# Sending parts of a layer's end to GpSimd and into idle slots, in a six-layer kernel

**Profile.** How to read it: one execution, slowest core, us unless ns; L and a number is a source line. 1 busy time by engine, 2 the same in 40 slices (tenths; PEclk the granted TensorE clock), 3 DMA queues, 4 the chain that set the end, 5 groups by cost and what they waited for, 6 DMA issues and landing times.

```text
span 1676.5 us, 38904 instructions
## 1 busy us (share of the span) xinstructions
PE 1451.7 (87%) x10269; PEld 1341.4 (80%) x10269; DVE 1312.8 (78%) x3982; ACT 1078.9 (64%) x2728; POOL 1061.9 (63%) x1680
## 2 busy tenths in 40 slices
PE   8799999889967999989759999685999992299996
PEld 8699999868856999988639999684888871199995
DVE  7789999779987888998877777544888984577774
ACT  4588888747735888867526676484777740066674
POOL 7528888676652244464668766641688987776665
PEclk9999999989976999999859999856989975599998
DMA  6111100390001111110312221131222201222210
GB/s 202 52 33 33 32 32 26 92 219 1 1 1 52 39 28 32 32 39 18 130 41 79 69 64 51 32 89 66 87 79 77 81 21 40 64 78 64 63 50 9
DMA packets 93273, 96.29 MB, mean 57 GB/s; under 512 B 12072, under 2 KB 75709, under 8 KB 92576
## 3 DMA queue, kind: packets, MB, share of 16 engines
q1 hardware_dynamic: 83168, 76.70, 16.0%
q0 software_dynamic: 9920, 17.35, 3.1%
HBM read 63.75 MB, written 33.78 MB: 58 GB/s over the span
## 4 chain that ended last, share of the span: by engine, by line
PE 70%; DVE 14%; POOL 6%; issue 5%; ACT 4%; DMA 1%; POOLq 0%; DVEq 0%; SPq 0%; ACTq 0%
PE banks L641 6%; PE banks L630 4%; PE banks L621 4%; PE banks L622 4%; PE banks L623 4%; PE banks L1262 3%; PE banks L1275 3%; PE banks L1264 3%; PE banks L1263 3%; PE banks L1276 3%; PE banks L1277 3%; PE banks L1302 3%; PE banks L1809 2%; PE banks L1810 2%; PE banks L642 2%
## 5 line engine op out<-in xcount | busy, mean ns | idle before, releaser
L1535 DVE TENSOR_TENSOR choice_hlo<-choice_h,choice_hhi 128x512 fp32r<-128x512 f32 x256 | 179.0, 740 | 26.8 <-ACT choice_hhi L1382 26.0
L1374 ACT ACTIVATE choice_h<-banks 128x512 f32<-128x512 f32 x256 | 152.5, 600 | 67.0 <-PE banks L1264 50.8
L912 DVE SCALAR_TENSOR_TENSOR top_h<-top_silu,top_xs,banks 128x176 f32<-128x176 f32 x364 | 128.5, 395 | 56.7 <-ACT top_silu L700 56.7
L948 POOL DMA_INDIRECT rt_rows<-X,top_slot x128 | 134.0, 1047 | 50.0 <-issue 35.6
L700 ACT ACTIVATE top_silu<-banks,top_xs 128x352 f32<-128x352 f32 x182 | 101.0, 555 | 88.6 <-PE banks L623 88.6
L1262 PE MATMUL banks<-choice_xin_hi,ec_w_hi 128*128 128x256 f32 x512 | 150.4, 294 | 4.8 <-ACT choice_xin_lo L1367 3.6
L1275 PE MATMUL banks<-choice_hhi,ec_w_hi 128*128 128x256 f32 x512 | 147.9, 289 | 4.9 <-DVE choice_hlo L1535 4.9
L1382 ACT ACTIVATE choice_hhi<-choice_h 128x512 fp32r<-128x512 f32 x256 | 146.5, 625 | 0.0
L1264 PE MATMUL banks<-choice_xin_hi,ec_w_lo 128*128 128x256 f32 x512 | 146.4, 286 | 0.0
L1263 PE MATMUL banks<-choice_xin_lo,ec_w_hi 128*128 128x256 f32 x512 | 146.4, 286 | 0.0
L1277 PE MATMUL banks<-choice_hhi,ec_w_lo 128*128 128x256 f32 x512 | 144.9, 283 | 0.0
(11 more groups left out here) (348 smaller groups left out, 5345.9 us busy)
## 6 DMA issues: line engine op xcount, KB each, us to landing
choice_token_row<-choice_tokens SPq DMA_DIRECT2D x64, 256.0 KB, 3.2
mlstm_run_row<-mlstm_run SPq DMA_DIRECT2D x32, 512.0 KB, 3.6
rt_rows<-rt_blank SPq DMA_DIRECT2D x2, 6188.0 KB, 36.5
top_xs<-rt_rows SPq DMA_DIRECT2D x182, 68.0 KB
X<-in_x SPq DMA_DIRECT2D x8, 512.0 KB, 7.0
ec_stage<-in_ec_w SPq DMA_DIRECT2D x2, 2048.0 KB
X<-rt_y SPq DMA_DIRECT2D x8, 512.0 KB, 6.8
rt_rows<-X,top_slot POOLq DMA_INDIRECT x128
```

The source lines that it names most:

```text
L1535: dve.tensor_tensor(flat(self.hlo), self.h[:, c, :], flat(self.hhi).bitcast(F32), ALU.subtract).then_inc(self.hlo_done, 1)
```

**Timings so far.**

| what | before |
|---|---|
| median of 3 runs | 1673.44 us (1667.56 to 1676.48) |
| profiled execution, its own time | 1678.24 us |
| span of the profiled execution | 1676.5 us |
| busy PE, DVE, ACT, POOL | 87%, 78%, 64%, 63% |
| chain of waits by engine | PE 70%, DVE 14%, POOL 6%, issue 5%, ACT 4% |
| `choice_token_row` load, from issue to landing | 3.2 us |
| second expert-choice layer's last expert matmuls | about 815 us |
| drain | up to about 854 us |
| first expert matmul of the top-2 layer | 879.24 us |

**Computes.**

```python
# expert choice (layers 1 and 3): per batch, each of 8 experts takes its 64 best tokens
probs_et = transpose(softmax(x @ gate_w), (0, 2, 1))
top_p, top_idx = top_k(probs_et, 64)
xin = take_along_axis(x, top_idx)                  # gather
y = gelu(xin @ w1) @ w2 * top_p                    # 128 -> 512 -> 128
out = zeros.at[b, top_idx].add(y)                  # scatter
# top-2 (layers 4 and 6): each token goes to its 2 best of 8 experts
topk_scores, topk_idx = top_k(x @ w_gate, 2)
gating = softmax(topk_scores)
hidden = silu(x @ w_g[e]) * (x @ w_u[e])           # 128 -> 176
y = sum over the two e of gating * (hidden @ w_d[e])
# order: choice, rwkv, choice, top2, mlstm, top2
x = x + 0.5 * choice(norm(x)); x = x + rwkv(norm(x)); x = x + 0.5 * choice(norm(x))
x = x + 0.5 * top2(norm(x));   x = x + mlstm(norm(x)); x = x + 0.5 * top2(norm(x))
```

**Change tried.** The one-hots of the scatter in the second expert-choice layer are made on GpSimd, not on VectorE. The low part of the mixed down weights (128x3584) is made on GpSimd, behind the choice layer's work there. Centring and splitting of the up weights, the splits of the down weights, and the page order, which ran at the drain's end or behind it, now stand in slots 66 to 74. Round 1 of the routing has one piece a slot in slots 46 to 56; the sends of round 0 have two DMAs in each of eight slots. The wait for the weights is split into one ahead of the first up matmul and one ahead of the first down matmul; SyncE waits for both.

```diff
-        self.pw = bk[0:4]
+        self.pw = (bk[0], bk[1], bk[3], bk[4])
...
+    CENTRE_AT = 66
+    DOWN_AT = (68, 70, 72)
+    ARRANGE_AT, SUMS_AT, TURN_AT = (70, 72, 74), 71, 73
+    CHOOSE_AT = (tuple(range(31, 42)), tuple(range(46, 57)), (62, 62, 63, 63, 64, 64, 64, 65, 65, 66, 66))
+    TANH_AT, RANK_AT = (35, 50, 64), (38, 53, 65)
+    PAGE_AT = ((42, 42, 43, 43, 44, 44), (57, 57, 58, 58, 59, 59), (67, 67, 67, 68, 68, 68))
+    SEND_AT = (tuple(range(45, 60, 2)), (61, 63, 65, 67), (71, 73, 75, 77))
+
...
-        return self.sh.banks[7 if not self.run and r < self.EARLY else 4]
+        return self.sh.banks[4 if self.run else 7 if r < self.EARLY else 6]
...
+        if inside(s - self.CENTRE_AT, E):
+            self.centre_up(pe, s - self.CENTRE_AT)
+        if s == self.SUMS_AT:
+            self.arrange_sums(pe)
+        if s == self.TURN_AT:
+            self.arrange_turn(pe)
...
+        if s == self.CENTRE_AT:
+            act.wait_ge(*self.w.idle)
+        if inside(s - self.CENTRE_AT, E):
+            self.up_hi(act, s - self.CENTRE_AT)
+        if s in self.DOWN_AT:
+            self.w.hi(act, self.DOWN_AT.index(s))
...
+        if s in self.ARRANGE_AT:
+            next(self.order, None)
+        if inside(s - self.CENTRE_AT - 1, E):
+            self.up_lo(dve, s - self.CENTRE_AT - 1)
+        if s - 1 in self.DOWN_AT[0:2]:
+            self.w.lo(dve, self.DOWN_AT.index(s - 1))
...
+    def centre_up(self, pe, e):
+        w = self.w
+        pe.wait_ge(w.up_in, w.GATES + 16)
+        need(pe, w.up_lo_done, e - 3)
+        pe.matmul(self.pw[e % 4][:, 0:self.UP], w.centre[:, :], w.up[:, e, :], start=True, stop=True).then_inc(w.centred, 1)
...
-        def centre_up(e):
-            pe.wait_ge(w.split.loaded, 16 * (w.split.loads + len(w.parts)))
-            need(pe, sh.weights_lo, w.ups_from() + e - 3 if e >= 4 else 0)
-            need(pe, self.score_kept, B if e == 2 else 0)
-            pe.matmul(self.pw[e % 4][:, 0:self.UP], w.centre[:, :], w.up[:, e, :], start=True, stop=True).then_inc(w.centred, 1)
-
-        if not self.run:
-            for e in range(E // 2):
-                centre_up(e)
-        self.arrange_sums(pe)
-        if not self.run:
-            for e in range(E // 2, E):
-                centre_up(e)
+        if self.run:
+            self.arrange_sums(pe)
+            self.arrange_turn(pe)
...
+            if not (self.run or i or u):
+                w.ready_up(pe)
...
+            self.w.lo(pool, 2)
...
-        self.w.split.once(sp, self.w.sync)
-        self.w.ready(sp)
+        if not self.run:
+            self.w.sync(sp)
+        self.w.ready_up(sp)
+        self.w.ready_down(sp)
...
+        for n in range(3):
+            if n == 2:
+                sp.wait_ge(*self.idle)
+            sp.dma_start(self.stage[n][:, :, :], self.sh.args[self.parts[n][2]]).then_inc(self.mixed_in if n == 2 else self.sh.weights_loaded, 16)
...
+    def hi(self, act, n):
+        if n == 2:
+            act.wait_ge(self.mixed_in, 16)
+        else:
+            act.wait_ge(self.sh.weights_loaded, self.LOADED + 32)
+        act.activation(self.parts[n][0], self.stage[n][:, :, :], ACT.Copy).then_inc(self.sh.weights_hi, 1)
+
+    def lo(self, eng, n):
+        hi, lo, _ = self.parts[n]
+        eng.wait_ge(self.sh.weights_hi, self.SPLIT + n + 1)
+        eng.tensor_tensor(lo, self.stage[n][:, :, :], hi.bitcast(F32), ALU.subtract).then_inc(
+            self.mixed_lo if n == 2 else self.sh.weights_lo, 1)
+
+    def ready_up(self, eng):
+        eng.wait_ge(self.up_lo_done, E)
+
+    def ready_down(self, eng):
+        eng.wait_ge(self.sh.weights_lo, self.SPLIT + 2)
+        eng.wait_ge(self.mixed_lo, 1)
...
+    def spread_tokens(self, eng, b, ub):
+
+        for n in range(EP):
+            at = self.slot_token[:, bass.ds(b - self.o, 1), n]
+            i = eng.tensor_scalar(self.spread[:, ub, n, :], self.sh.iota_tok[:, :], at, None, ALU.is_equal)
+        i.then_inc(self.spread_done, 1)
...
-                        self.after.w.split_parts(act)
...
-                if e % 2 and self.has(self.back(g, e)):
-                    spread(self.back(g, e), ((e - 1) // 2) % 2)
+                if e % 2 and self.has(self.back(g, e)) and self.after is None:
+                    need(dve, self.scattered, self.back(g, e) - 1)
+                    self.spread_tokens(dve, self.back(g, e), ((e - 1) // 2) % 2)
...
-                    if self.drain(g, e) == 4:
-                        self.after.w.split.rest(dve)
...
+                        need(pool, self.scattered, b - 1)
+                        self.spread_tokens(pool, b, ((e - 1) // 2) % 2)
```

More of the change, by code:

```diff
@@ L165, in __init__ @@
         self.x_done = self.sem("x_done")
-        self.gates_in = self.sem("gate_weights_in")
+        self.gates_in, self.centring = self.sem("gates_and_up_in"), self.sem("centring_steps")
         self.weights_loaded, self.weights_hi, self.weights_lo = (self.sem(f"weights_{n}") for n in ("loaded", "hi_done", "lo_done"))
@@ L442, in __init__ @@
         self.pu, self.ph, self.py, self.px = (sh.psum[:, 0:2, :], sh.psum[:, 2:4, :]), bk[4], bk[5:7], bk[7]
-        self.pw = bk[0:4]
+        self.pw = (bk[0], bk[1], bk[3], bk[4])
         s = lambda n: sh.sem(f"{tag}_{n}")
-        self.xT_ready, self.xT_done, self.scored = s("xT_ready"), s("xT_done"), s("late_scored")
         self.route, self.gap_done, self.tanh_done, self.score_kept = s("route_steps"), s("gap_done"), s("tanh_done"), s("score_kept")
@@ L448, in __init__ @@
         self.slot_done, self.sent, self.sent_last = s("slot_done"), s("sent"), s("sent_last_round")
-        self.arranged, self.pplace = s("page_order_steps"), bk[5]
+        self.arranged = s("page_order_steps")
         self.xs_in = [s(f"xs_in{i}") for i in range(self.RING)]
@@ L459, with turned_with @@
     COUNTS_AT = 20
[L460 to L464, removed]
+    CENTRE_AT = 66
[5 more added lines that the diff above has]
+    SEND_AT = (tuple(range(45, 60, 2)), (61, 63, 65, 67), (71, 73, 75, 77))
+    def turned_with(self, choice, runs):
+        self.xT_ready, self.xT_done, self.scored = choice.xT_ready, choice.xT_done, choice.scored
+        self.turned = runs * B
     def stand(self, layer, run):
@@ L469, in stand @@
         self.n0 = self.NBLK * run
+        self.pplace = self.sh.banks[5 if run else 7]
     def rank_bank(self, r):
-        return self.sh.banks[7 if not self.run and r < self.EARLY else 4]
+        return self.sh.banks[4 if self.run else 7 if r < self.EARLY else 6]
     def turns(self, m, ring):
@@ L516, in slot_score @@
             return None
-        pe.wait_ge(self.xT_done, b + 1)
+        pe.wait_ge(self.xT_done, self.turned + b + 1)
         for t in range(TP):
@@ L535, in slot_scalar @@
         if inside(b) and s % 2 == 0:
-            act.wait_ge(self.xT_ready, b + 1)
+            act.wait_ge(self.xT_ready, self.turned + b + 1)
             need(act, self.score_kept, b - 1)
@@ L539, in slot_scalar @@
         if s > self.LAST_DOWN and s % 2 and inside(b):
-            act.wait_ge(self.scored, (s - self.LAST_DOWN + 1) // 2)
+            act.wait_ge(self.scored, self.turned + (s - self.LAST_DOWN + 1) // 2)
             self.slot_keep(act, s)
@@ L548, in slot_vector @@
             self.parts = [[part(dve, r) for part in (self.choose, self.page)] for r in range(self.EARLY)]
+            self.order = self.arrange(dve)
         for r in range(self.EARLY):
@@ L576, in arrange_sums, with arrange_turn @@
         pe.matmul(self.pplace[:, 1:2], d.ones[:, :], self.page_open[:, 0:1], start=True, stop=True).then_inc(self.arranged, 1)
+    def arrange_turn(self, pe):
         pe.wait_ge(self.arranged, self.ARRANGED * self.run + 11)
@@ L634, in down @@
             a, b, p = pair(u)
+            if not (self.run or i or u):
+                w.ready_down(pe)
             pe.wait_ge(self.hlo_done, self.count(i, u))
@@ L657, in tensor @@
         regs = w.registers(pe)
-        w.ready(pe)
+        pe.wait_ge(self.arranged, self.ARRANGED * (self.run + 1))
         turn_in(0, 0)
@@ L668, in gate_tanh, with up_hi, up_lo @@
         act.activation(self.tk[:, 3, :], self.tk[:, 2, :], ACT.Tanh, scale=0.5).then_inc(self.tanh_done, 1)
-    def up_hi(self, act, first, last):
+    def up_hi(self, act, e):
         w = self.w
[L672 to L681, removed]
+        act.wait_ge(w.centred, w.CENTRED + e + 1)
+        act.activation(w.up_hi[:, e, :], self.pw[e % 4][:, 0:self.UP], ACT.Copy).then_inc(w.up_hi_done, 1)
+    def up_lo(self, dve, e):
+        w = self.w
+        dve.wait_ge(w.up_hi_done, e + 1)
+        dve.tensor_tensor(w.up_lo[:, e, :], self.pw[e % 4][:, 0:self.UP], w.up_hi[:, e, :].bitcast(F32),
+                          ALU.subtract).then_inc(w.up_lo_done, 1)
     def scalar(self, act):
         w = self.w
-        if not self.run:
-            self.up_hi(act, 0, E // 2)
         self.gate_tanh(act, self.EARLY)
-        if not self.run:
-            self.up_hi(act, E // 2, E)
         def xhi(i, u):
```

(39 more changed lines are left out.)

**Outcome.** Change in run time: +1.6%.

The changed kernel takes 1700.44 us as the median of 4 runs (1695.84 to 1707.34), against 1674.96 us (1667.56 to 1676.53, 4 runs): a ratio of 1.0164 with a 95% interval of 1.0115 to 1.0214, so it is slower by 25.5 us. The profiled execution has a span of 1701.5 us against 1676.5.

A forecast was written before the change was run, and what follows sets the result against it. It took VectorE to nearly set the groups' pace and GpSimd's sends and mixed low part to bound the page loads; some 6 us from the groups plus 4 from the drain, summed as 10 to 12, gave 1662 us, range 1648 to 1676.

The forecast's parts named there:

- VectorE nearly sets the pace of the groups, so work taken off it comes back.: Expert groups: VectorE busy 36.38 of 40 us, TensorE 34.59; moving one-hots off VectorE returns some 6 us.
- A set of one-hots takes GpSimd "at least 1.3 us".: Second expert-choice layer's scatter: a batch's set, 1.11 us on VectorE, estimated from GpSimd's 128x512 tensor_scalar of 0.62 us.
- The drain yields some 4 us, since the page loads wait for the sends.: Drain: VectorE alone could finish about 14 us sooner, but the wait moves to GpSimd, leaving some 4 us.
- The low part of the mixed down weights, made on GpSimd behind the sends, is off the path but for the page loads, and takes 6.5 us.: Drain: the 3584-column mixed subtraction leaves VectorE for GpSimd, estimated 6.5 us; page loads wait for it.
- the bound of 8.8: Mixed subtraction on GpSimd: at most 8.8 us for 3584 columns, from 0.63 us for 256 columns.
- The sends bound the page loads.: Hand-over to top-2: page loads wait for three rounds of sends, ending near 865 us instead of 870.48.
- 6 us from the groups and 4 from the drain add up.: Whole change: some 6 us from the groups and some 4 us from the drain, summed to 10 to 12 us.
- The way to the other side: GpSimd needs 2.4 us or more a set, and the time ends near 1685.: All 32 batches: GpSimd's one-hot sets hold VectorE up meanwhile, 1685 us; chance of slower 0.11.

**Why the prediction was wrong.**

The change was forecast to win 10 to 12 us: 6 in the groups (the 64 slots with expert matmuls) and 4 in the drain (the 16 slots behind them that only scatter) and the hand-over to the top-2 layer. It lost 25.5 us. **The main cause is the four scatter one-hots of each batch on GpSimd:** with them back on VectorE and everything else of the change kept, the kernel took 1673.9 us against 1700.4, and moved alone into the kernel before they made it 1708.1 us against 1674.0, 2.0% slower.

- *VectorE nearly sets the pace of the groups, so work taken off it comes back.* VectorE did get its time back (from 560 to 800 us of the span it was 171.4 us busy instead of 207.5), but TensorE got none: it was 224.6 us busy instead of 229.0. VectorE now waited 55.6 us for GpSimd instead of 16.2. What did help is the rest of the change, by the look of it the wider spacing of the routing, which was not tested alone: with both moves to GpSimd undone (the one-hots and the low part of the mixed down weights), the expert matmuls ended at 811.2 us against 815.3.
- *A set of one-hots takes GpSimd "at least 1.3 us".* This is the step that failed. A set took 4.46 us on average; 1.3 was meant as a floor, and the forecast charged nothing for what lay above it. The estimate scaled a 128x512 tensor_scalar of GpSimd with two constants (0.62 us), and the one-hot has one operation and a per-partition scalar. Timed alone at 128x256, the first form takes 0.41 us and the one-hot's 0.92. With 103 us more in a 240 us stretch GpSimd was 219.3 us busy (116.2 before), and what stands behind the one-hots in its program came late: the high part of the experts' result `y`, the norms and the sends. The expert matmuls ended 10.4 us later. With only two of the four one-hots on GpSimd (178.4 us busy) they ended at 811.4 us, no later than with none, 812.0: in the groups it was the size of the set that decided.
- *The drain yields some 4 us, since the page loads wait for the sends.* It lost 12.0 us up to the last scores and 5.1 us behind them. Each batch's scatter now waited for a set of one-hots on GpSimd, which stood between the sends, and GpSimd was busy for 45.1 of the drain's 50.5 us. Half the one-hots, which cost nothing in the groups, brought the last scores 4.5 us later. The forecast added no one-hot to this path.
- *The low part of the mixed down weights, made on GpSimd behind the sends, is off the path but for the page loads, and takes 6.5 us.* It took 7.74 us, between the estimate and the bound of 8.8, and the first page load did wait for it (done at 901.3 us, load issued at 902.2). What was missed is that VectorE, then paging the last routing round, stood still for it: an operation of 28 columns took 8.41 us, and 0.18 again with the subtraction back on VectorE. With only the one-hots undone, the first up matmul of the top-2 layer came at 880.1 us, not at the 876 of the forecast; with the subtraction on VectorE as well it came at 875.2, and the time fell from 1673.9 to 1668.0 us. Beside the slow one-hots the same move of the subtraction gave 0.9 us, which is within the spread of the runs.
- *The sends bound the page loads.* This holds with both moves undone, the fastest of the kernels: there the transfer of the last send started at 868.6 and took 2.3 us, the load of the first page took 1.9 us, and its transposition on TensorE started at 873.7. The forecast had 865 for the end of the sends; in the changed kernel, behind the one-hots, they ended at 893.6.
- *6 us from the groups and 4 from the drain add up.* They do not. The forecast's own mark, a first up matmul at 876 us and not 879.2, is 3.2 us for all that happens up to there, and the 6 us of the groups were put on top. With both moves undone the groups ended 4.1 us sooner, the first up matmul came 3.8 us sooner and the kernel was 5.5 us faster, so even without any loss on GpSimd the sum was about twice too large.
- *The way to the other side: GpSimd needs 2.4 us or more a set, and the time ends near 1685.* The costly set was the right cause, its price too low by nearly half and its chance of 0.11 far too small. It also named VectorE being held; from 560 to 800 us a 128x512 subtraction of VectorE with two inputs in SBUF had a median of 686 ns against 692 before, so in the groups that was not the way. The queue of GpSimd was.

**What to carry to other kernels.**

Before work moves to an engine that looks half idle, price it from a row of the same operation with the same kinds of operands on that engine; a row of the same opcode with two constants was wrong here by a factor of more than two (0.41 against 0.92 us). Then ask what stands behind it in that engine's program order: GpSimd's idle time (it was busy for 116 of 240 us) was for 113.4 us waiting for one input. With work for 74% of the stretch (half the one-hots) it still delayed nothing there, with 91% it set the pace; in the drain, where each batch waits for it directly, the half already cost time. A long GpSimd operation can also stop VectorE: a 0.18 us step became 8.41 us. And where gains are read off as marks in one timeline, a later mark contains the earlier ones; they are not added.

**What the runs showed of the hardware.**

- GpSimd tensor_scalar, 128x256, f32 in and fp32r out, with no other compute engine at work: two constants with multiply and add 0.41 us; one operation with a constant 0.85; one operation with a per-partition scalar 0.92 to 0.94; is_equal with it and then a multiply 1.15 to 1.16. is_equal and multiply cost the same.
- A VectorE scalar_tensor_tensor of 128x28 with both tensors in SBUF took 8.41 us beside a GpSimd tensor_tensor of 128x3584 (7.74 us), and 0.17 to 0.18 us in all its executions in the kernel before and in the changed kernel with that subtraction on VectorE; with only the one-hots undone it took 8.41 us too. The Trainium skill says in "SBUF — State Buffer", section "Who interferes with whom", that a VectorE instruction with two SBUF inputs contends with a GpSimd instruction that reads SBUF; both traces agree. It did not always hold VectorE: beside the one-hots on GpSimd a 128x512 subtraction of VectorE with two SBUF inputs kept its 0.68 us (median), and it was the one-hot that took 1.26 us instead of 0.92. In the records of the long hold VectorE's operation starts 0.6 us before GpSimd's; what decides which of the two has to wait is not shown. It also goes the other way: beside VectorE's 3.89 us subtraction a GpSimd tensor_tensor of 128x2 took 3.06 us instead of 0.20 (both moves undone), and a GpSimd indirect DMA 4.58 us instead of 0.96 (the kernel before).
- The 128x3584 subtraction took 3.89 us on VectorE and 7.74 on GpSimd, a factor of 1.99; the one-hot took 0.35 us (median) on VectorE and 0.94 on GpSimd, a factor of 2.7. "GPSIMD Engine Reference" of the Trainium skill, section 4.1, gives about 2 for two-input operations, with which the first agrees, and calls one-input ones roughly line-rate. The one-hot has one tile as input and is 2.7 times slower than on VectorE, so here the measurement decides; of the six forms timed on GpSimd only multiply and add with two constants, 0.41 us, comes near the 0.35 us of VectorE's one-hot.
